# Moving the side work of an attention layer to other slots of a four-engine schedule, with 64-row score tiles

## The chip, the cores and the metric

One core of a Trainium2 chip runs the whole layer in one launch. The metric is the device time of one execution in microseconds; less is better. PE or TensorE is the matmul engine, PEld its weight loads, DVE is VectorE, ACT is ScalarE, POOL is GpSimd, SP is SyncE, which here only issues DMAs.

## What is computed

```
x: (8, 512, 128)                                   # batches, tokens, channels; 16 heads of 8 channels
q, k, v = x @ wq.T + bq, x @ wk.T + bk, x @ wv.T + bv        # per head
q, k = rope(q), rope(k)
att = softmax(where(causal, q @ k.T / sqrt(8), -1e10))
x1 = layernorm(x + (att @ v) @ wp.T + bp)
xq, xs = mx_quantize(x1)      # blocks of 32 channels, scale = max|block| / 7.5, values rounded to an FP6 grid
wq, ws = mx_quantize(weight)
x2 = layernorm(x1 + (xq * xs) @ (wq * ws).T + bias)          # the result
```

## The kernel before

Everything is for one batch at a time, B = 8 batches of T = 512 tokens. The 16 heads are worked off in NG = 4 groups of 4 heads, and a group in SLOTS = 10 units, so a batch has 40 **slots**, written (g, k): group g, unit k. All of it is unrolled, and each engine's program is written out by its own loop over the same slots (`body(b, par)` in `pe`, `act`, `dve`, `gp`), tied together with semaphores. The order in each engine's queue is the program's order; nothing is reordered by a scheduler.

In every slot of batch b the engines do this:

- TensorE: `score_unit` (L629, L633, L635) makes scores with tokens on the rows, on 64 contraction rows, for a group that lies two groups ahead (group g+2 of b, or g-2 of batch b+1), into one of three banks `max_ps`; it waits until the row maxima of the unit three banks ago are taken. `softmax_bank` (L653) makes the transposed scores less the row maximum of group g, into one of two banks `exp_ps`; it waits until the exponential two slots ago is done. In certain slots `value_part` (L674) multiplies the previous group's probabilities with v. `VALUES_AT` says in which.
- VectorE: `row_maxima` (L1144) over the bank that the score unit filled; at unit 9 of a group `split_maxima` (L1164, L1168).
- ScalarE: the exponential (L955) of the slot.
- GpSimd: at each odd k the causal mask (L1514) on the last two banks of probabilities.

So 320 exponentials in all, and the first one of each batch marks its start below. Around this stands the side work, in the slots that the tables `MISC` (TensorE, with its row-maximum copies on ScalarE), `ACT_AT`, `DVE_AT` and `POOL_AT` name. In a slot an engine does its regular work first and then the side work. The chains are:

- q and k of batch b+2 (batches 0 to 5 do this, `has_front`): TensorE projects (`q`, `k` in `MISC`, L589), ScalarE copies two halves swapped (`q_swap`, `k_swap`, L927), VectorE multiplies by the cosine (`q_cos`, `k_cos`, L1123), GpSimd multiplies by the sine and adds (`sin` L532, `sum` L537), ScalarE takes the bf16 high part (`hi`, L936), GpSimd subtracts it (`rest`, L542), ScalarE takes the middle part (`mid`, L940), GpSimd the low part (`lo`, L547), and SyncE writes the parts to DRAM (`write_parts`) and stacks them back later (`stack`).
- Row maxima: `max` in `MISC` turns the split maxima of a group (L706), ScalarE copies them (L948), SyncE sends them as two small DMAs (`send_max_rows`), and `softmax_bank` of that group's unit 0 waits for these.
- y: `value_part` ends, ScalarE copies it (`y_copy`, L961), TensorE turns it (`y`, L582), VectorE divides (`y_norm`, L1178, L1181), TensorE turns it back (`y_back`), ScalarE copies (L917), TensorE projects (`project`, L596), VectorE adds the residual (`add1`, L1188) that GpSimd gave its bias (`bias1`, L1523).
- First norm of batch b-1: `stats1`, `moments1` on VectorE (L1194, L1201), `deviation1` on GpSimd (L1527, L1529), `shift1` on VectorE (L1207), four tiles `norm1` on ScalarE (L972).
- Quantization: `block_scales` on VectorE, `over_scales` on GpSimd (L554), `half_ulp` on ScalarE (L966), `step_down` on GpSimd (L566), `binades` on VectorE (L1231, L1234), `round_add`, `round_sub`, `dequantize` on GpSimd (L570, L574, L560), then `xd` on TensorE (L582), its copy on ScalarE (L917), `linear` on TensorE (L596), `add2` on VectorE (L1188), which needs `bias2` of GpSimd (L1536).
- Second norm of batch b-2: `stats2`, `moments2`, `deviation2`, `shift2`, `norm2`, the same engines and lines as the first.

The misc results share two PSUM banks in turn. The last batch has no batch behind it: there VectorE does the quantization of b-1 (`quantize_last`), and after its slots a tail in half tiles finishes the batch itself.

SyncE has one queue, in `body` of `sync`; it waits at each DMA for what it needs, so one late wait holds back all DMAs behind it.

## Time and profile before

| | us |
|---|---|
| median of 3 runs (430.25 to 436.64) | 434.65 |
| the profiled execution | 434.68 |
| its span, first to last instruction | 433.0 |
| TensorE busy | 370.2 (85%) |
| VectorE busy | 328.3 (76%) |
| ScalarE busy | 274.2 (63%) |
| GpSimd busy | 238.7 (55%) |
| mean granted TensorE clock | 0.872 |

The busy time of TensorE is the union of its overlapping matmuls. A granted clock of 1.00 is 2.4 GHz, 0.50 is 1.2 GHz; a mean between the two says how the time was divided between them. "Idle before, and who ended it" stands in square brackets in the timeline's rows.

### The profile page before, as it was taken

The page shows a single profiled execution, that of the slowest core. Times are in us where ns is not written, and L with a number is a line of the kernel's source. Part 1 is how long each engine was busy: PE and PEld are TensorE (multiplying, and loading weights), DVE is VectorE, ACT ScalarE, POOL GpSimd, SP SyncE. Part 2 cuts the span into 40 slices and gives each one's busy share as a digit, 9 for nine tenths or more (in the row PEclk, how much of TensorE's full clock was granted, in tenths as well). Part 3 has the DMA queues.
Part 4 walks back from the last instruction along what each step waited for, and adds up shares of the span by engine and source line. Part 5 has one row for each costly group of instructions (what it writes and reads, how often), then busy time and mean ns, then how long its engine had stood idle before and what let it go on. Part 6 is the DMA issues. An engine that isn't in the chain of part 4 may idle for free.

```text
span 433.0 us, 9735 instructions
## 1 busy us (share of the span) xinstructions
PE 370.2 (85%) x3650; PEld 189.5 (44%) x3650; DVE 328.3 (76%) x827; ACT 274.2 (63%) x528; POOL 238.7 (55%) x321
## 2 busy tenths in 40 slices
PE   5889898889887997989877997979977999778753
PEld 1345444344453545354444544544544555432332
DVE  5875988679867796859867696859967798783575
ACT  3754876578568675669567685578657577755521
POOL 3582754367846476646946377556854375334421
PEclk9885899699988897869987798869988899995995
DMA  7514830743064401723064300733045100010000
GB/s 249 169 57 138 176 106 2 173 76 100 2 164 86 123 4 58 160 46 110 2 165 85 108 17 5 184 63 123 3 122 103 51 2 3 2 51 2 4 23 24
DMA packets 27331, 33.99 MB, mean 79 GB/s; under 512 B 3120, under 2 KB 24336, under 8 KB 25936
## 3 DMA queue, kind: packets, MB, share of 16 engines
q1 hardware_dynamic: 26276, 32.25, 29.3%
q10 hardware_dynamic: 1008, 1.12, 0.8%
q8 instruction: 29, 0.48, 0.5%
q14 instruction: 18, 0.15, 0.1%
HBM read 18.15 MB, written 14.68 MB: 76 GB/s over the span
## 4 chain that ended last, share of the span: by engine, by line
PE 37%; DVE 29%; POOL 15%; ACT 10%; issue 5%; DMA 3%; POOLq 0%; ACTq 0%; DVEq 0%
DVE rowmax L1144 13%; PE max_ps L629 8%; PE misc L596 5%; PE val_ps L674 5%; PE misc L582 4%; PE exp_ps L653 4%; PE misc L589 3%; ACT prob L955 3%; PE max_ps L633 2%; DVE stats L1194 2%; POOL rstd L1529 2%; DVE nmr L1207 2%; POOL xq L566 2%; ACT y_raw L961 2%; POOL rot_b L542 2%
## 5 line engine op out<-in xcount | busy, mean ns | idle before, releaser
L1144 DVE TENSOR_REDUCE rowmax<-max_ps 128x1 f32<-128x384 f32 (+2 forms) x448 | 216.7, 529 | 69.9 <-PE max_ps L635 69.2
L955 ACT ACTIVATE prob<-exp_ps 128x512 f32<-128x512 f32 x320 | 184.1, 593 | 85.9 <-PE exp_ps L653 84.2
L1514 POOL TENSOR_SCALAR_AFFINE_SELECT prob<-prob 128x512 f32<-128x512 f32 (+1 forms) x160 | 87.7, 549 | 133.4 <-ACT prob L955 133.3
L653 PE MATMUL exp_ps<-qs,ks 64*128 64x384 bf16 (+3 forms) x512 | 133.3, 327 | 11.1 <-ACT prob L955 11.1
L629 PE MATMUL max_ps<-ks,qs 64*128 64x384 bf16 (+3 forms) x512 | 126.0, 325 | 6.7 <-DVE rowmax L1144 4.8
L674 PE MATMUL val_ps<-prob,val 128*32 128x256 f32 (+1 forms) x1488 | 103.3, 366 | 0.0
L633 PE MATMUL max_ps<-causal_bf,sides_bf 64*128 64x256 bf16 (+1 forms) x320 | 83.5, 267 | 0.0
L629 PEld LDWEIGHTS max_ps<-ks,qs 64*128 64x128 bf16 x512 | 35.3, 97 | 92.5 <-DVE rowmax L1144 46.6
L635 PE MATMUL max_ps<-causal_bf,sides_bf 64*128 64x128 bf16 (+1 forms) x320 | 68.9, 218 | 0.0
L653 PEld LDWEIGHTS exp_ps<-qs,ks 64*128 64x128 bf16 x512 | 34.9, 97 | 22.2 <-ACT prob L955 15.7
L674 PEld LDWEIGHTS val_ps<-prob,val 128*32 128x32 f32 x1488 | 31.8, 110 | 24.8 <-issue 19.5
L635 PEld LDWEIGHTS max_ps<-causal_bf,sides_bf 64*128 64x128 bf16 x320 | 32.5, 103 | 17.3 <-issue 5.6
L633 PEld LDWEIGHTS max_ps<-causal_bf,sides_bf 64*128 64x128 bf16 x320 | 31.8, 101 | 8.5 <-issue 1.0
L582 PE MATMUL misc<-tab,y_raw 128*128 128x128 f32 x60 | 11.4, 320 | 21.7 <-ACT y_raw L961 21.6
L972 ACT ACTIVATE x<-x,nmr,rstd 128x128 f32<-128x128 f32 x48 | 23.3, 485 | 7.1 <-DVE nmr L1207 7.1
L927 ACT ACTIVATE rot_b<-misc,bcol 64x512 f32<-64x512 f32 x32 | 21.8, 682 | 7.3 <-PE misc L589 6.8
L589 PE MATMUL misc<-xT,wT 128*128 128x512 f32 x32 | 21.0, 747 | 3.9 <-DVE rot_a L1123 1.6
L547 POOL TENSOR_TENSOR part<-rot_b,part 128x512 bf16<-128x512 f32 x14 | 16.1, 1154 | 6.8 <-ACT part L940 6.8
L537 POOL TENSOR_TENSOR rot_a<-rot_a,rot_b 128x512 f32<-128x512 f32 x14 | 17.7, 1267 | 1.7 <-DVE rot_a L1123 1.3
L582 PEld LDWEIGHTS misc<-tab,y_raw 128*128 128x128 f32 x60 | 7.2, 156 | 25.5 <-ACT y_raw L961 25.5
L532 POOL TENSOR_TENSOR rot_b<-rot_b,tab 128x512 f32<-128x512 f32 x14 | 17.8, 1272 | 0.8 <-ACT rot_b L927 0.8
L940 ACT ACTIVATE part<-rot_b 128x512 bf16<-128x512 f32 x16 | 9.9, 623 | 12.3 <-POOL rot_b L542 12.1
(164 smaller groups left out, 436.1 us busy)
## 6 DMA issues: line engine op xcount, KB each, us to landing
qs<-q_parts SPq DMA_DIRECT2D x14, 384.0 KB
ks<-k_parts SPq DMA_DIRECT2D x14, 384.0 KB, 6.2
q_parts<-part SPq DMA_DIRECT2D x8, 384.0 KB, 2.6
k_parts<-part SPq DMA_DIRECT2D x8, 384.0 KB, 2.6
q_parts<-part SPq DMA_DIRECT2D x8, 256.0 KB, 2.9
k_parts<-part SPq DMA_DIRECT2D x8, 256.0 KB, 2.9
x_res<-x SPq DMA_DIRECT2D x8, 256.0 KB, 3.0
xT<-xT SPq DMA_DIRECT2D x7, 256.0 KB, 3.1
```

The costliest lines, as they stand in the source:

```text
L582: last = nc.tensor.transpose(use.ps[:, i * P:(i + 1) * P], src(i), ident)
L589: nc.tensor.matmul(use.ps[:, :], wT[:, w, :], xT[par][:, :], start=True, stop=True)\
L629: nc.tensor.matmul(bank[:, at:at + width], qs[par][half(s), p, i * P:width], ks[par][half(s), p, 0:width], start=at == 0, stop=False, skip ...
L633: nc.tensor.matmul(diagonal, sides_bf[rows, 0, :], causal_bf[rows, 0, 0:w, :], start=False, stop=False, skip_group_check=True)
L635: nc.tensor.matmul(diagonal[:, :, 64:P], sides_bf[rows, 1, :], causal_bf[rows, 1, 0:w, 64:P], start=False, stop=True, skip_group_check=Tru ...
L653: last = nc.tensor.matmul(exp_ps[k % 2][:, at:at + T - j * P], ks[par][half(s), p, j * P:(j + 1) * P], qs[par][half(s), p, j * P:T], start ...
L674: last = nc.tensor.matmul(val_ps[32 * c:32 * c + VW, at:at + width], value_columns(par, j, g, c), pr, start=starts, stop=j == 2 and g in ( ...
L927: last = nc.scalar.activation(rot_b[to:to + 64, which, :], use.ps[at:at + 64, :], ACT.Identity, bias=bcol[at:at + 64, which:which + 1])
L955: nc.scalar.activation(prob[g % 2][:, k, :], exp_ps[k % 2][:, :], ACT.Exp, scale=EXP_SCALE).then_inc(exp_done, 1)
L972: one = nc.scalar.activation(h[:, i, :], h[:, i, :], ACT.Identity, bias=nmr[:, which, i:i + 1], scale=rstd[:, which, i:i + 1])
L1144: return V.tensor_reduce(to, scores, X, ALU.max)
L1514: G.affine_select(out=at, in_=at, compare_op=ALU.is_ge, fill=0.0, base=0, pattern=pattern, channel_multiplier=-1).then_inc(masked, 1)
```

## The change

The tables get other slots, and one DMA another place in SyncE's queue. The slots that the text below speaks of:

| what | engine | before | after |
|---|---|---|---|
| q, k | TensorE | (0,2), (1,4) | (0,0), (1,4) |
| max | TensorE, ScalarE | (0,3), (1,2), (2,3), (3,3) | (0,3), (1,5), (2,2), (3,1) |
| y, after y_copy | TensorE, ScalarE | (0,8) after (0,7); (3,6) after (3,5) | (0,8) after (0,6); (3,7) after (3,5) |
| v, xd, linear | TensorE | (2,7), (3,5), (3,8) | (2,9), (3,6), (3,8) |
| k_swap, k_cos, k_sum | ScalarE, VectorE, GpSimd | (1,5)+(1,6), (2,1), (2,1) | (1,4)+(1,6), (1,7), (2,1) |
| k_hi, k_rest, k_mid, k_lo | ScalarE, GpSimd | (2,3), (3,3), (3,4), (3,6) | (2,4), (2,4), (3,1), (3,1) |
| add1, stats1, moments1 | VectorE | (1,4), (1,5), (1,6) | (1,3), (1,3), (1,4) |
| deviation1, shift1, norm1 | GpSimd, VectorE, ScalarE | (1,6), (1,8), from (1,9) | (0,9), (1,7), from (1,7) |
| block_scales, over_scales, half_ulp | | (2,3), (2,4), (2,5) | (2,3), (2,3), (2,7) |
| step_down, binades, round, dequantize | | (2,6), (2,7), (2,8), (3,0) | (2,4), (2,9), (2,9), (2,9) |
| bias2, add2 | GpSimd, VectorE | (3,2), (3,9) | (3,2), (3,8) |
| shift2, norm2 | VectorE, ScalarE | (0,5), (0,5) (0,6) (0,9) (1,0) | (0,6), (0,7) (1,2) (1,3) (1,6) |
| last batch: half_ulp_last, quantize_last | ScalarE, VectorE | (2,2), (2,0)+(2,2) | (2,3), (2,4)+(3,1) |

```diff
-                   "k_rest": (3, 3), "k_lo": (3, 6), "step_down": (2, 6),
-                   "round_add": (2, 8), "round_sub": (2, 8), "dequantize": (3, 0), "bias2": (3, 2)}
+                  "over_scales": (2, 3), "k_rest": (2, 4), "k_lo": (3, 1), "step_down": (2, 4), "round_add": (2, 9), "round_sub": (2, 9),
+                  "dequantize": (2, 9), "bias2": (3, 2)}
...
-                     {0: A, 1: B1, 4: C1, 5: D1, 6: E1}, {0: A, 1: B1, 2: C1, 3: D1, 4: E1})
+                     {1: [(0, 0, 2)], 2: [(0, 2, 4)], 3: [(1, 1, 3)], 5: [(1, 3, 4), (3, 3, 4)], 7: [(2, 2, 4)]},
+                     {0: [(0, 0, 2)], 1: [(0, 2, 4)], 2: [(1, 1, 3)], 4: [(1, 3, 4), (3, 3, 4)], 5: [(2, 2, 4)]})
...
         def has_front(b):
-            return not is_at(b, B - 2, B - 1)
+            return not is_at(b, B - 2, B - 1, B)
...
             def body(b, par):
-                if has_front(b) and not is_at(b, 0):
-                    load_x(sp, b + 2, par, misc_use(b - 1, "v"))
                 if not is_at(b, 0, B - 1):
                     stack(sp, b + 1, 1 - par, 0)
...
                 if not is_at(b, B - 1):
                     send_max_rows(sp, b + 1, 0, misc_use(b, "max", 3), 1 - par)
+                if has_front(b + 1):
+                    load_x(sp, b + 3, 1 - par, misc_use(b, "v"))
                 if has_front(b):
                     write_parts(sp, b + 2, 1)
```

In the rows below, each with what it waits for in brackets, the changed kernel's lines have numbers that are 4 lower (L1510 is L1514). First GpSimd in groups 2 and 3 of batch 2, before; L554 is over_scales, L566 step_down, L570 and L574 the rounding, L560 dequantize, L1536 bias2, L542 k_rest, L547 k_lo, L1514 the masks:

```order
L566 TENSOR_TENSOR xq<-xq,mag 128x512 [waits ulp_done]
L1514 AFFINE_SELECT prob<-prob 128x2x256 [waits exp_done,masks_cast]
L570 TENSOR_TENSOR rnd<-xq,mag 128x512 [waits mag_done]
L574 TENSOR_TENSOR rnd<-rnd,mag 128x512 [waits add_done]
L1514 AFFINE_SELECT prob<-prob 128x4x128 [waits exp_done,masks_cast]
L560 TENSOR_TENSOR rnd<-rnd,mxs 128x512 [waits rnd_done]
L1514 AFFINE_SELECT prob<-prob 128x2x128 [waits exp_done,masks_cast]
L1536 TENSOR_TENSOR x_bias<-x,brow 128x512 [waits mv2_done,x1_done]
L1514 AFFINE_SELECT prob<-prob 128x2x128 [waits exp_done,masks_cast]
L542 TENSOR_TENSOR rot_b<-rot_a,part 128x512 [waits hi_done]
L1514 AFFINE_SELECT prob<-prob 128x2x256 [waits exp_done,masks_cast]
L547 TENSOR_TENSOR part<-rot_b,part 128x512 [waits mid_done]
```

The same place after:

```order
L538 TENSOR_TENSOR rot_b<-rot_a,part 128x512 [waits hi_done]
L562 TENSOR_TENSOR xq<-xq,mag 128x512 [waits ulp_done]
L1510 AFFINE_SELECT prob<-prob 128x2x256 [waits exp_done,masks_cast] x2
L1510 AFFINE_SELECT prob<-prob 128x4x128 [waits exp_done,masks_cast]
L566 TENSOR_TENSOR rnd<-xq,mag 128x512 [waits mag_done]
L570 TENSOR_TENSOR rnd<-rnd,mag 128x512 [waits add_done]
L556 TENSOR_TENSOR rnd<-rnd,mxs 128x512 [waits rnd_done]
L1510 AFFINE_SELECT prob<-prob 128x2x128 [waits exp_done,masks_cast]
L543 TENSOR_TENSOR part<-rot_b,part 128x512 [waits mid_done]
L1532 TENSOR_TENSOR x_bias<-x,brow 128x512 [waits mv2_done,x1_done]
```

k_rest (L542, now L538) has moved from behind the whole quantization to ahead of step_down, and three masks stand in one run behind step_down.

ScalarE at the same place (groups 2 and 3 of batch 1), before; L966 is half_ulp, L955 the exponentials, L948 the maxima, L940 k_mid, L961 the y copy:

```order
L966 ACTIVATE mag<-xq 128x512
L955 ACTIVATE prob<-exp_ps 128x512 x8
L948 ACTIVATE maxrow<-misc 32x128
L955 ACTIVATE prob<-exp_ps 128x512
L940 ACTIVATE part<-rot_b 128x512
L955 ACTIVATE prob<-exp_ps 128x512
L961 ACTIVATE y_raw<-val_ps 128x512
```

After:

```order
L962 ACTIVATE mag<-xq 128x512
L951 ACTIVATE prob<-exp_ps 128x512 x4
L944 ACTIVATE maxrow<-misc 32x128
L936 ACTIVATE part<-rot_b 128x512
L951 ACTIVATE prob<-exp_ps 128x512 x4
L957 ACTIVATE y_raw<-val_ps 128x512
```

k_mid (L940, now L936) stands four exponentials ahead of the y copy instead of one, right behind the copy of the maxima.

GpSimd at the end of group 0 and in group 1 of batch 2, before; L537 is q_sum, L542 q_rest, L547 q_lo, L1527 and L1529 deviation1:

```order
L537 TENSOR_TENSOR rot_a<-rot_a,rot_b 128x512 [waits sine_done,misc_free0]
L1514 AFFINE_SELECT prob<-prob 128x2x256 [waits exp_done,masks_cast]
L1514 AFFINE_SELECT prob<-prob 128x4x128 [waits exp_done,masks_cast]
L542 TENSOR_TENSOR rot_b<-rot_a,part 128x512 [waits hi_done]
L1514 AFFINE_SELECT prob<-prob 128x2x128 [waits exp_done,masks_cast] x2
L547 TENSOR_TENSOR part<-rot_b,part 128x512 [waits mid_done]
L1514 AFFINE_SELECT prob<-prob 128x2x256 [waits exp_done,masks_cast]
L1527 TENSOR_TENSOR vpe<-mv,eps 128x4 [waits mv1_done]
L1529 TENSOR_TENSOR rstd<-vpe,half 128x4 [waits vpe1_done]
```

After:

```order
L1519 TENSOR_TENSOR x_res<-x_res,brow 128x512 [waits mv1_done,res_loaded,late_in]
L538 TENSOR_TENSOR rot_b<-rot_a,part 128x512 [waits hi_done]
L1510 AFFINE_SELECT prob<-prob 128x4x128 [waits exp_done,masks_cast]
L1523 TENSOR_TENSOR vpe<-mv,eps 128x4 [waits mv1_done]
L1525 TENSOR_TENSOR rstd<-vpe,half 128x4 [waits vpe1_done]
L1510 AFFINE_SELECT prob<-prob 128x2x128 [waits exp_done,masks_cast]
L543 TENSOR_TENSOR part<-rot_b,part 128x512 [waits mid_done]
L1510 AFFINE_SELECT prob<-prob 128x2x128 [waits exp_done,masks_cast]
```

deviation1 (L1523 and L1525 after the change) now stands ahead of two masks and q_lo.

## Rows read from the trace of the kernel before

**Rows 1.** busy time by stretch: batches 1, 3, 4 and 6

```profile
core 0: us, PE busy (x) PEld busy (x) DVE busy (x) ACT busy (x) POOL busy (x), PEclk, DMA share, GB/s
79.00:125.52 46.52, 41.64 (x456) 21.58 (x454) 35.31 (x85) 32.01 (x61) 28.87 (x36) 0.92 0.34 83
...
174.93:222.71 47.78, 42.43 (x452) 22.50 (x448) 37.90 (x97) 33.45 (x67) 30.73 (x39) 0.89 0.33 78
222.71:274.02 51.31, 45.27 (x452) 23.98 (x448) 38.07 (x97) 33.44 (x66) 30.73 (x39) 0.83 0.33 85
...
321.82:364.60 42.78, 38.97 (x448) 21.22 (x444) 35.68 (x96) 28.64 (x59) 21.73 (x32) 0.92 0.25 52
```

**Rows 2.** waits: who for whom, us in total, times, longest

```profile
PE misc L582 <- ACT y_raw L961: 21.6, 14, 2.5
...
ACT part L940 <- POOL rot_b L542: 12.1, 7, 2.3
...
ACT x L972 <- DVE nmr L1207: 7.1, 7, 1.2
...
ACT mag L966 <- DVE xq L554: 2.4, 1, 2.4
```

**Rows 3.** timeline of GpSimd, batch 3, slots (3,0) to (3,4)

```profile
211.72 0.64 POOL L1514 TENSOR_SCALAR_AFFINE_SELECT prob<-prob 128x512 f32<-128x512 f32 x1
212.33 1.05 POOL L560 TENSOR_TENSOR rnd<-rnd,mxs 128x512 f32<-128x512 f32 x1
...
215.31 1.15 POOL L542 TENSOR_TENSOR rot_b<-rot_a,part 128x512 f32<-128x512 f32 x1
```

**Rows 4.** timeline of ScalarE and TensorE at slot (3,4): batches 3, 1 and 5

```profile
216.49 0.63 ACT L940 ACTIVATE part<-rot_b 128x512 bf16<-128x512 f32 x1 [2.25 <-POOL rot_b L542]
...
218.15 0.66 PE L582 MATMUL misc<-tab,y_raw 128*128 128x128 f32 x4 [2.45 <-ACT y_raw L961]
...
120.45 0.86 PE L582 MATMUL misc<-tab,y_raw 128*128 128x128 f32 x4 [2.46 <-ACT y_raw L961]
...
317.20 0.66 PE L582 MATMUL misc<-tab,y_raw 128*128 128x128 f32 x4 [2.47 <-ACT y_raw L961]
```

**Rows 5.** timeline of ScalarE and TensorE, batch 3, slots (0,5) to (0,8)

```profile
182.53 0.49 ACT L972 ACTIVATE x<-x,nmr,rstd 128x128 f32<-128x128 f32 x1 [1.15 <-DVE nmr L1207]
...
183.56 0.39 PE L653 MATMUL exp_ps<-qs,ks 64*128 64x256 bf16 x2 [0.94 <-ACT prob L955]
184.91 0.66 PE L582 MATMUL misc<-tab,y_raw 128*128 128x128 f32 x4 [0.96 <-ACT y_raw L961]
```

**Rows 6.** busy time by stretch, behind a stall and in a full stretch

```profile
169.08:175.38 6.30, 6.30 (x42) 4.34 (x42) 3.20 (x7) 2.95 (x6) 2.21 (x4) 0.50 0.54 168
...
204.00:214.00 10.00, 9.42 (x128) 4.95 (x127) 9.24 (x23) 6.96 (x14) 8.29 (x11) 1.00 0.01 2
```

**Rows 7.** groups of instructions, GpSimd: busy us, mean ns

```profile
L570 POOL TENSOR_TENSOR rnd<-xq,mag 128x512 f32<-128x512 f32 x6 | 7.6, 1272 | 5.0 <-DVE mag L1234 5.0
```

**Rows 8.** timeline of VectorE, batch 3, slots (1,3) and (1,4)

```profile
193.23 0.76 DVE L1144 TENSOR_REDUCE rowmax<-max_ps 128x1 f32<-128x384 f32 x2 [1.68 <-PE max_ps L635]
193.91 0.68 DVE L1188 TENSOR_TENSOR x<-misc,x_res 128x512 f32<-128x512 f32 x1
```

**Rows 9.** line L1207 (ns min/median/max), and VectorE and GpSimd around 181.6

```profile
L1207 DVE SCALAR_TENSOR_TENSOR nmr<-mv,rstd x14: 181/584/865, 101.0 to 407.2; 128x4 f32<-128x4 f32 x14
...
181.63 0.86 DVE L1207 SCALAR_TENSOR_TENSOR nmr<-mv,rstd 128x4 f32<-128x4 f32 x1
...
181.20 1.28 POOL L532 TENSOR_TENSOR rot_b<-rot_b,tab 128x512 f32<-128x512 f32 x1
```

**Rows 10.** batch 0: issue of xT, its landing time, start of q on TensorE

```profile
36.33 0.36 SPq L411 DMA_DIRECT2D xT<-xT  x1
...
DMA to landing us min/median/max: 2.4/3.1/4.5
...
39.72 2.07 PE L589 MATMUL misc<-xT,wT 128*128 128x512 f32 x2
```

30 lines of the change are left out of this document (12 added, 18 removed), and 1 row of the table VALUES_AT.

## The prediction

> **What bounds the kernel now.** I read the totals first: TensorE is busy 85% of the span, VectorE 76%, ScalarE 63%, GpSimd 55%, so no engine is full and the order of the work matters. Then I cut the span at the first exponential of each batch, 40 exponentials apart, and asked for busy times by stretch [rows 1]. Batches 1 to 5, which also make q and k for a later batch, run from 79.00 to 321.82: 242.8 us together, 48.6 on average, from 46.5 (batch 1) to 51.3 (batch 4). Batch 6, which makes no q and k, takes 42.8. The last batch and a tail follow, up to 433. In the same rows TensorE's busy time plus its idle time is the length, and its busy time holds a part that is only there because the granted clock stood at 0.5 for some of the stretch: with mean clock c, a share 2(1-c) of the time ran at 1.2 GHz, and half of that would have been saved at 2.4. Batch 3: 42.43 - 0.11 x 47.78 = 37.2 us of work at full clock. In the same way batch 1 gives 37.9, batch 4 36.5, and batch 6, without q and k, 38.97 - 0.08 x 42.78 = 35.5. So a batch is 37.2 us of TensorE work, plus its idle time (5.35 us in batch 3), plus the loss by the clock (5.3 us in batch 3, 8.7 in batch 4). VectorE has nearly as much to do, 37.9 us in batch 3, at a clock that does not change. The change can only touch the second and third part, and can't go below VectorE's 37.9.
>
> **Where the idle time is.** The list of waits [rows 2] names it: TensorE waits 21.6 us for copies of y (L961); ScalarE waits 12.1 us in 7 pieces for GpSimd's L542 before the middle part of k, 7.1 us in 7 pieces for VectorE's L1207 before the second norm. The timeline of batch 3 shows how.
>
> Stall K, at slot (3,4) (group 3, unit 4). GpSimd does dequantize (L560), the bias (L1536) and only then the rest of k (L542), until 216.46 [rows 3]. ScalarE reaches the middle part of k (L940) at 214.25 and sits 2.25 us; the exponential and the y copy stand behind it in its queue. TensorE has gone on to y (L582) and stands still for 2.45 us [rows 4]. It comes five times, once in each of batches 1 to 5, with 2.45 to 2.47 us; the first and the last stand beside it.
>
> Stall N, at (0,5): ScalarE waits 1.15 us for L1207 of the same slot, TensorE 0.94 us for ScalarE, and straight after it 0.96 us for the y copy of (0,7), since y is turned at (0,8), one slot behind its copy [rows 5].
>
> The clock: in the 6.3 us from 169.08, right behind stall K of batch 2, the granted clock is 0.50 with TensorE busy all the time (6.30 of 6.30 us), while it was 1.00 over the 10 us of 204 to 214 with 9.42 us busy [rows 6]. Idle TensorE is followed by the 1.2 GHz level. The Trainium skill says so too (TensorE: Matmul & The Clock Gate, "What's actually happening": activity releases the throttle, an idle spell brings it back). By that rule alone the whole loss by the clock could go with the long idle spells, which is rival E; batch 6, without stall K and still at 0.92, speaks against it.
>
> **The change, part by part.** No instruction is added or dropped; the 40 slots keep their scores, exponentials and masks, and the other work changes places.
>
> *K front.* k_rest goes from (3,3), behind bias_x1, to (2,4), ahead of step_down; k_mid from (3,4) to (3,1), k_lo from (3,6) to (3,1). Between GpSimd's L542 and ScalarE's L940 there are now seven slots. Stall K goes: 2.45 us of TensorE idle time per batch. What is late next there is dequantize. GpSimd now waits at step_down (2,4) for half_ulp, which ScalarE does at (2,7). From the end of half_ulp it has 1.27 (step_down) + 3 x 0.64 (masks of units 5, 7, 9) + 1.27 + 1.27 + 1.05 and some gaps, 7.0 us (GpSimd's operations with two 128x512 inputs take 1.27, dequantize 1.05, a mask 0.64) [rows 3, 7]. TensorE wants the result at (3,6), nine slots after that exponential, less its lead of up to two slots (it has two banks of scores ahead of ScalarE): seven to eight slots of 1.08 us (43.3 / 40, below), 7.6 to 8.7 us, less the 0.6 us of half_ulp. A near tie: I put 0.4 us.
>
> *Second norm.* shift2 stands at (0,6), the first L972 at (0,7), one slot on instead of none: the 0.94 goes. *y.* The copy is at (0,6) and y stays at (0,8); in group 3 y moves from (3,6) to (3,7) behind a copy at (3,5): the 0.96 goes. Together 1.9 us. The value pieces end earlier or later with them (the last piece of group 3 at 5 instead of 4), same matmuls, no cost.
>
> *First norm and projection.* add1 and stats1 move up to (1,3), moments1 to (1,4). VectorE waited 1.68 us there for TensorE, which was in the projection [rows 8]; now the addition (0.68 us) and the statistics fall into that wait. In exchange shift1 comes to (1,7), behind k_cos in the same slot (0.7 us, as the addition of [rows 8], which has the same size), and the first L972 to (1,7) too: this rebuilds stall N's pattern once. L1207 itself works on 4 columns, and takes 181 ns at best, 584 in the median, 865 at most [rows 9]: the long one at 181.63 began inside GpSimd's L532 and ended with it. ScalarE can then wait up to 0.7 + 0.87 = 1.6 us less the 0.7 us by which VectorE may start its slot earlier, 0.9 us, of which TensorE with its lead feels about half: 0.4 us. The Trainium skill has this as a rule (SBUF — State Buffer, "Who interferes with whom": VectorE operations with two SBUF inputs, or in a two-port mode, and GpSimd exclude each other for a whole instruction). It speaks against this change, which packs GpSimd's work into unbroken runs at (1,4) to (2,1) and (2,7) to (3,5), just where shift1 and binades stand. By it the two shifts and binades of a batch could each be held for most of an operation of 1.27 us, which by itself would add up to 3 us a batch and 15 us in all, and the forecast would be 421. The rows show 0.4 us (median) to 0.7 us (longest) over the shortest case, and that much is in them already before the change, so the sum has nothing for it but the 0.4 above.
>
> *deviation1 at (0,9)* waits for moments1 at (1,4): GpSimd stands still for five slots, with the masks of units (1,1), (1,3) and q_lo behind it. It then has 1.3 + 0.4 + 1.15 + 0.4 us until mask (1,3), whose first reader on TensorE is (2,1), over six slots on; k_sum ends about 9 us after, k_hi is wanted at (2,4), ten slots on. Hidden.
>
> *max rows, x load.* max of (1,5) instead of (1,2) leaves the small DMA three slots less before (2,0); it has five slots left, 5.4 us less TensorE's lead. I put nothing, and the price if that fails is the rest of a landing, bounded by the 2.4 us of the shortest one of xT in [rows 10]. load_x moves ahead of write_parts, so that q, wanted two slots sooner, finds its xT. In batch 0 it is the other way: q is now at (0,0), and its xT is issued at 36.33 with 2.4 to 4.5 us to landing; TensorE gets there two slots before its 39.72 of now [rows 10]. Three slots' worth of scores come behind it: +1.5 us once, between 0 (they catch up) and 2.2.
>
> **The sum for a batch with q and k.** Idle: 5.35 - 2.45 - 1.90 = 1.0 left, + 0.4 + 0.4, + 1.5 because VectorE now has 37.9 us of work in about 43 and will often be the last. That makes 3.3. I take the extra 1.5 from batch 6, the nearest rows: it has 35.7 us of VectorE work in 42.8 and still 3.8 us of TensorE idle time. Clock: I take 0.935, between the 0.92 of batches 1 and 6 and the 1.00 of the full-clock stretches, 2.8 us. Length 37.2 + 3.3 + 2.8 = 43.3; five of them 216.5 instead of 242.8: -26.3 us. Batch 6 has stall N and y too, -2.0. The last batch loses part of ScalarE's wait for VectorE's quantization, whose norm comes a slot earlier and half_ulp a slot later, -1.5. Batch 0: +1.5. Tail unchanged. Sum -28.3. The profiled execution took 434.68 us around a span of 433.0, and the median of the runs is 434.65: 434.7 - 28.3 = 406.4 us.
>
> Bounds: at the share of VectorE in the full-clock stretch, 9.24 of 10 us [rows 6], a batch takes 37.9 / 0.924 = 41.0 us: 434.7 - 5 x 7.6 - 2 = 395. With all idle time back in another place and the clock as now, it is 434.
>
> **Rivals.**
> A. VectorE and GpSimd become the bound. For it: 92% VectorE in the full-clock stretch, and GpSimd's long runs. Against it: in that stretch TensorE still had 94%. A batch would take 45.5: 434.7 - 5 x 3.1 - 1 = 418.
> B. The clock stays as it is, because short idle spells in groups 0 and 1 are enough to lower it: 37.2 + 3.3 + 5.3 = 45.8, so 420. For it: batch 6 has no stall K and still loses 3.4 us by the clock. The Trainium skill speaks for it as well (same page, "A second HAM failure mode: psum-queue depth-cycling": short idle spells between groups of matmuls keep the clock swinging).
> C. The stall only moves: dequantize is 2 to 3 us late at (3,6), TensorE idles at L582 for xd as it did for y, the clock falls in the same place. 48 us a batch: 431. Against it: the 7.0 us against 7 to 8.
> D. Slower: GpSimd's queue. Its two waits (deviation1 at (0,9), step_down at (2,4)) hold masks back; work behind them is 11 us after half_ulp up to bias_x1 and mask (3,3). If that run is so late that xd, then add2 at (3,8), which needs bias_x1, and the value pieces of the next (0,0) wait too, TensorE idles at three places. It decides from about 7 us more idle time per batch than in my sum: 50.5 us a batch, 444.
>
> E. The clock's loss goes entirely: batches run at VectorE's pace of 41.0 us: 395. For it: 1.00 over the full stretch [rows 6]. Against it: batch 6.
>
> **How the numbers follow.** Forecast 0.55, A 0.17, B 0.10, C 0.08, D 0.05, E 0.05. The forecast's own range is 396 to 417 (a batch of 41.3 to 45.4); A and B reach to 424, half of C lies above; 395 to 427 leaves out under 2 in 10. What a measurement here tells from no change is 2%, 8.7 us: faster is under 426. That is the forecast, E, and nearly all of A and of B: 0.83. Within 2%: C and the ends of A and B, 0.12. Slower: D, 0.05.
>
> **What would show it.** Right: no wait of ScalarE for L542's successor; TensorE's wait for y copies from 21.6 us to under 6; busy TensorE at about 37.2 plus the clock's part; batches 1 to 5 all within 42 to 45 us; a wait of about 2 us for xT at the start of batch 0; a short wait of L972 at (1,7). Wrong: idle time at L582 for xd, or of L1188 for bias_x1 (C, D); a mean clock in batches 1 to 5 no better than 0.88 (B); VectorE at 95% with TensorE waiting for row maxima (A).

## The result: 376.99 us, and the profile after

| | before | after | forecast |
|---|---|---|---|
| median, us | 434.68 (430.25 to 436.64) | 376.99 (376.36 to 378.24, 4 runs) | 406.4 (395 to 427) |
| ratio to before, 95% interval | | 0.869 (0.862 to 0.876) | 0.935 |
| span of the profiled execution | 433.0 | 374.6 | 404.7 |
| mean granted clock | 0.872 | 0.948 | |

The kernel became 57.7 us faster, twice the 28.3 that I had forecast, and the time lies 18 us below the lower end of my range. More runs of the same kernel, after_again below, gave 377.16 (375.52 to 380.95), ratio 0.879 (0.872 to 0.886). Executions more than 1.5% above the fastest of the same kernel are left out of every ratio in this document, while medians and ranges hold them all, so where the two differ the ratio is the one to go by.

The totals of the page, after. Line numbers are those of before less 4.

```profile
PE 334.4 (89%) x3650; PEld 174.9 (47%) x3650; DVE 324.6 (87%) x827; ACT 270.9 (72%) x528; POOL 240.1 (64%) x321
...
PEclk9895588999999999999999999999999999999985
```

Same instructions, and TensorE is busy 334.4 us instead of 370.2: that part of its work is not gone, it runs at the higher clock. VectorE now has nearly as large a share of the span as TensorE.

Busy time by stretch, cut at the first exponential of each batch as in [rows 1]: batches 0, 1, 3, 4, 6, 7 and the tail; the last row is all of the span in which the clock never leaves 1.00.

```profile
core 0: us, PE busy (x) PEld busy (x) DVE busy (x) ACT busy (x) POOL busy (x), PEclk, DMA share, GB/s
38.39:82.45 44.06, 37.80 (x380) 18.26 (x384) 36.82 (x84) 28.99 (x55) 22.28 (x30) 0.84 0.49 127
82.45:121.64 39.19, 38.10 (x456) 20.46 (x455) 35.16 (x87) 31.39 (x62) 28.99 (x36) 1.00 0.38 93
...
160.91:200.18 39.27, 37.44 (x452) 20.28 (x448) 37.13 (x97) 32.72 (x66) 30.84 (x39) 1.00 0.41 103
200.18:239.43 39.25, 37.43 (x452) 20.27 (x448) 37.11 (x97) 32.72 (x67) 30.83 (x39) 1.00 0.45 104
...
278.69:314.77 36.08, 34.87 (x448) 19.50 (x444) 34.59 (x95) 28.30 (x58) 21.52 (x31) 1.00 0.29 63
314.77:349.40 34.63, 31.60 (x387) 15.42 (x383) 28.38 (x81) 26.63 (x52) 18.43 (x29) 1.00 0.07 18
349.40:374.60 25.20, 12.40 (x74) 6.71 (x66) 16.25 (x57) 5.86 (x15) 6.36 (x12) 0.77 0.08 22
...
59.43:363.22 303.79, 283.37 (x3406) 151.35 (x3398) 278.28 (x729) 237.34 (x469) 209.01 (x276) 1.00 0.34 83
```

The same stretches of before that [rows 1] did not hold: batch 0 and the last batch.

```profile
37.87:79.00 41.13, 36.78 (x380) 18.00 (x384) 35.46 (x85) 28.82 (x55) 22.10 (x30) 0.87 0.48 124
364.60:408.00 43.40, 36.10 (x380) 16.00 (x382) 29.16 (x83) 26.27 (x51) 17.19 (x29) 0.88 0.05 14
```

The reader is to see three things. Batches 1 to 5 last 39.2 to 39.3 us, all alike, where they were 46.5 to 51.3. TensorE's busy time in batches 2 to 5 is 37.4 us, close to the 37.2 of work at full clock that I had worked out, with nothing on top for the clock. And its idle time is 39.27 - 37.44 = 1.83 us in batch 3 (1.09 in batch 1), where VectorE is busy 37.13 of 39.27 us, 94.5%.

With length = work at full clock + idle time + what the clock costs (half of the time at 1.2 GHz), as in the prediction:

| | length before → after | work | idle | clock | forecast of the length |
|---|---|---|---|---|---|
| start, to the first exponential | 37.9 → 38.4 | | | | 0 |
| batch 0 | 41.1 → 44.1 | -0.9 | +1.9 | +1.9 | +1.5 |
| batches 1 to 5 together | 242.8 → 196.2 | +1.6 | -19.0 | -29.2 | -26.3 |
| batch 6 | 42.8 → 36.1 | -0.5 | -2.6 | -3.6 | -2.0 |
| last batch | 43.4 → 34.6 | +0.6 | -4.3 | -5.1 | -1.5 |
| tail | 24.9 → 25.2 | | | | 0 |

The last batch is the largest saving for its size, and by this split 36.0 of the 58.4 us are the clock's (29.2 + 3.6 + 5.1 - 1.9). The split is bookkeeping: half of the time at 1.2 GHz is what the same matmuls would have saved at 2.4, and filler_before below shows that less comes back when the clock alone is mended.

The waits after, who for whom, us in total, times, longest:

```profile
ACT prob L951 <- PE exp_ps L649: 42.1, 89, 1.4
...
POOL vpe L1523 <- DVE mv L1197: 24.5, 9, 4.9
DVE rowmax L1140 <- PE max_ps L631: 22.5, 36, 2.3
...
ACT x L968 <- DVE nmr L1203: 6.0, 10, 1.2
...
PEld misc L578 <- POOL rnd L556: 2.6, 6, 0.4
PEld misc L578 <- ACT y_raw L957: 2.5, 8, 0.4
```

Against [rows 2]: ScalarE's 12.1 us for the rest of k are gone from the list, and TensorE's 21.6 us for the copies of y are gone too; its weight loads wait 2.5 us for them, where they had waited 25.5. GpSimd waited 10.6 us for the moments before (1.15 a time in batches 1 to 5) and waits 24.5 now: deviation1 at (0,9) stands still for 2.83 us in each of batches 2 to 5.

The timeline of batch 3 at the three places of the prediction: k_mid (L936, stall K's place), xd, the near tie (L556, L578), then L1203 at (1,7), and the two idle spells of TensorE over 0.4 us that are left in the batch.

```profile
191.69 0.61 ACT L936 ACTIVATE part<-rot_b 128x512 bf16<-128x512 f32 x1
...
194.44 1.05 POOL L556 TENSOR_TENSOR rnd<-rnd,mxs 128x512 f32<-128x512 f32 x1
...
195.54 0.66 PE L578 MATMUL misc<-tab,rnd 128*128 128x128 f32 x4 [0.20 <-POOL rnd L556]
...
180.05 0.49 ACT L968 ACTIVATE x<-x,nmr,rstd 128x128 f32<-128x128 f32 x1 [0.42 <-DVE nmr L1203]
...
169.89 0.37 PE L625 MATMUL max_ps<-ks,qs 64*128 64x512 bf16 x1 [0.66 <-DVE rowmax L1140]
172.56 0.39 PE L625 MATMUL max_ps<-ks,qs 64*128 64x512 bf16 x1 [0.51 <-DVE rowmax L1140]
```

k_mid has no bracket: its input was there. xd makes TensorE wait 0.20 us (0.4 forecast). Both remaining idle spells of TensorE end with VectorE's row maxima. In this batch TensorE waits for VectorE and no longer for a hand-off of the side work; what holds VectorE up just before the first of the two spells is shown in the last section.

### The profile page after: what moved, and what is told of

It reads as the page before. It is cut to its first block, busy times and chain, and to the rows that moved or that the text cites. A ratio compares the mean times of both kernels' runs of the same rounds, so it can differ in the third digit from the quotient of the medians.

```text
span 374.6 us, 9735 instructions
## 1 busy us (share of the span) xinstructions
PE 334.4 (89%) x3650; PEld 174.9 (47%) x3650; DVE 324.6 (87%) x827; ACT 270.9 (72%) x528; POOL 240.1 (64%) x321
## 4 chain that ended last, share of the span: by engine, by line
DVE 33%; PE 29%; POOL 15%; ACT 11%; issue 8%; DMA 4%; POOLq 0%; ACTq 0%
DVE rowmax L1140 19%; PE val_ps L670 6%; ACT prob L951 6%; PE max_ps L625 5%; POOL prob L1510 5%; PE exp_ps L649 3%; PE misc L585 3%; PE misc L592 3%; DVE stats L1190 2%; POOL rnd L570 2%; POOL rot_b L528 2%; POOL rnd L566 2%; POOL rnd L556 2%; DMA prob<-picks 2%; PE max_ps L629 1%
## 5 line engine op out<-in xcount | busy, mean ns | idle before, releaser
L1140 DVE TENSOR_REDUCE rowmax<-max_ps 128x1 f32<-128x384 f32 (+2 forms) x448 | 212.3, 526 | 23.4 <-PE max_ps L631 22.5
L625 PE MATMUL max_ps<-ks,qs 64*128 64x384 bf16 (+3 forms) x512 | 118.3, 309 | 13.3 <-DVE rowmax L1140 10.7
L649 PE MATMUL exp_ps<-qs,ks 64*128 64x128 bf16 (+3 forms) x512 | 123.6, 306 | 3.6 <-ACT prob L951 3.5
L1510 POOL TENSOR_SCALAR_AFFINE_SELECT prob<-prob 128x512 f32<-128x512 f32 (+1 forms) x160 | 88.4, 565 | 55.4 <-ACT prob L951 55.2
L670 PE MATMUL val_ps<-prob,val 128*32 128x256 f32 (+1 forms) x1488 | 99.7, 355 | 0.0
L629 PE MATMUL max_ps<-causal_bf,sides_bf 64*128 64x256 bf16 (+1 forms) x320 | 79.4, 255 | 0.0
L625 PEld LDWEIGHTS max_ps<-ks,qs 64*128 64x128 bf16 x512 | 35.0, 95 | 88.6 <-issue 51.3
L631 PE MATMUL max_ps<-causal_bf,sides_bf 64*128 64x128 bf16 (+1 forms) x320 | 66.0, 210 | 0.0
L631 PEld LDWEIGHTS max_ps<-causal_bf,sides_bf 64*128 64x128 bf16 x320 | 30.6, 97 | 12.2 <-issue 1.1
L629 PEld LDWEIGHTS max_ps<-causal_bf,sides_bf 64*128 64x128 bf16 x320 | 30.6, 97 | 7.1 <-issue 1.3
L923 ACT ACTIVATE rot_b<-misc,bcol 64x512 f32<-64x512 f32 x32 | 21.8, 682 | 12.1 <-PE misc L585 11.7
L1523 POOL TENSOR_TENSOR vpe<-mv,eps 128x4 f32<-128x4 f32 x14 | 2.8, 202 | 24.5 <-DVE mv L1197 24.5
L538 POOL TENSOR_TENSOR rot_b<-rot_a,part 128x512 f32<-128x512 f32 x14 | 16.2, 1157 | 1.0 <-ACT part L932 1.0
L1525 POOL TENSOR_TENSOR rstd<-vpe,half 128x4 f32<-128x4 f32 x14 | 14.3, 1021 | 1.1
```

Source lines behind the costliest of these rows:

```text
L625: nc.tensor.matmul(bank[:, at:at + width], qs[par][half(s), p, i * P:width], ks[par][half(s), p, 0:width], start=at == 0, stop=False, skip ...
L629: nc.tensor.matmul(diagonal, sides_bf[rows, 0, :], causal_bf[rows, 0, 0:w, :], start=False, stop=False, skip_group_check=True)
L631: nc.tensor.matmul(diagonal[:, :, 64:P], sides_bf[rows, 1, :], causal_bf[rows, 1, 0:w, 64:P], start=False, stop=True, skip_group_check=Tru ...
L649: last = nc.tensor.matmul(exp_ps[k % 2][:, at:at + T - j * P], ks[par][half(s), p, j * P:(j + 1) * P], qs[par][half(s), p, j * P:T], start ...
L670: last = nc.tensor.matmul(val_ps[32 * c:32 * c + VW, at:at + width], value_columns(par, j, g, c), pr, start=starts, stop=j == 2 and g in ( ...
L923: last = nc.scalar.activation(rot_b[to:to + 64, which, :], use.ps[at:at + 64, :], ACT.Identity, bias=bcol[at:at + 64, which:which + 1])
```

## Experiments

Each is either the kernel before with a part of the change, or the changed kernel with a part of it undone or with something added. Slots not named stay; the diffs show the tables' entries alone. Ratios are to the kernel before, measured in the same set of runs, with a 95% interval.

| run | what | median (range), us | ratio |
|---|---|---|---|
| k_front_only | before + stall K's move | 426.78 (422.94 to 429.82) | 0.977 (0.966 to 0.988) |
| norm2_y_only | before + second norm and y | 410.92 (405.71 to 412.25) | 0.944 (0.933 to 0.955) |
| three_stalls_only | before + both | 393.81 (391.93 to 395.61) | 0.911 (0.899 to 0.923) |
| filler_before | before + idle matmuls in the waits | 419.20 (416.33 to 421.05) | 0.966 (0.956 to 0.976) |
| k_front_undone | after, k late again | 407.62 (402.26 to 413.41) | 0.929 (0.919 to 0.939) |
| norm2_y_undone | after, second norm and y copy as before | 398.34 (395.51 to 400.77) | 0.923 (0.911 to 0.935) |
| norm2_y_undone_filled | the same + idle matmuls | 388.19 (387.30 to 393.16) | 0.890 (0.883 to 0.897) |
| norm1_undone | after, first norm as before | 396.33 (390.49 to 397.01) | 0.911 (0.889 to 0.933) |
| quantization_undone | after, quantization as before | 386.40 (385.77 to 387.71) | 0.887 (0.881 to 0.893) |
| last_undone | after, last batch's entries as before | 379.70 (377.69 to 384.08) | 0.871 (0.860 to 0.882) |
| q_two_later | after, q at (0,2) | 379.46 (374.07 to 383.19) | 0.870 (0.853 to 0.887) |
| q_later_in_batch_0 | the same in batch 0 alone | 378.30 (376.63 to 380.60) | 0.868 (0.861 to 0.875) |
| fill_before_batch_0 | after + 8 idle matmuls ahead of batch 0 | 376.38 (374.76 to 379.00) | |
| fill_batch_0_too | the same + 2 in each of 15 slots of batch 0 | 380.05 (372.74 to 387.54) | |
| fill_both_ends | idle matmuls ahead of batch 0 and in the last | 376.45 (374.73 to 380.06) | 0.878 (0.870 to 0.885) |
| after_again | the changed kernel itself, more runs | 377.16 (375.52 to 380.95) | 0.879 (0.872 to 0.886) |

Three parts of the change stand in no run by themselves: the other places of the value pieces (`VALUES_AT`), the other slots of the row maxima, and the earlier place of the x load in SyncE's queue.

### Parts of the change alone

**k_front_only**

```diff
-"k_mid": (3, 4)    "k_rest": (3, 3), "k_lo": (3, 6)
+"k_mid": (3, 1)    "k_rest": (2, 5), "k_lo": (3, 1)
```

> The kernel before with one part of the change alone: k_rest at (2,5), k_mid and k_lo at (3,1), so that stall K goes. Theory 1 (an idle spell of TensorE costs its own length and then a stretch at 1.2 GHz): 5 x 2.45 us of idle time plus 5 x 3.4 us of clock loss (6.8 us at half clock behind each stall K), so about 405 us, mean clock in batches 1 to 5 about 0.94. Theory 2 (the clock is low for the density of the work, not for the stalls): 5 x 2.45 alone, about 422 us, clock as before. Theory 3 (the wait only moves to the next late thing): within 2% of before.

Measured: 7 us faster by the medians, 10 by the ratio, whose interval reaches from 5 to 15 us. Neither theory holds (405 and 422 us): stalls N and y were left, and the clock kept falling behind them. Its batches 1 to 5 take 46.25 us on average. The stretch of batch 3:

```profile
170.94:217.45 46.51, 41.42 (x452) 21.73 (x456) 37.77 (x97) 33.67 (x65) 30.65 (x40) 0.93 0.35 87
```

Taking stall K away alone gives 10 us, and the same move is worth 26 in the finished kernel (k_front_undone, below), both by the ratios. Idle time is still 5.1 us here: the other waits took the freed time. 6.8 us of the batch still run at 1.2 GHz, behind stalls N and y. Its last batch, which has no stall K at all, took 50.2 us in the profiled execution with 29 us at 1.2 GHz, against 43.4 before; part of what was won in the middle was lost there. That execution, 429.8 us, is one of the two long ones of four; the others took 422.9 and 423.9.

**norm2_y_only**

```diff
-"shift2": (0, 5)    "norm2": [(0, 5), (0, 6), (0, 9), (1, 0)]    "y_copy": [(3, 5), (0, 7)]    ((3, 6), "y")
+"shift2": (0, 6)    "norm2": [(0, 7), (1, 2), (1, 3), (1, 6)]    "y_copy": [(3, 5), (0, 6)]    ((3, 7), "y")
```

> The kernel before with shift2 at (0,6), norm2 at (0,7), (1,2), (1,3), (1,6), the y copy at (0,6), and y of group 3 at (3,7); stall K stays. Theory 1: 1.9 us of idle time and 3.4 us of clock loss in each of 6 batches, about 403 us. Theory 2: idle time alone, 423 us.

Measured: 23 us faster, between the two theories (403 and 423). The batches no longer agree with each other: 42.4 us for batch 3, with 0.6 us at 1.2 GHz, and 48.4 us for batch 4, with 6.8. Batch 4, and what stands in it:

```profile
212.70:261.06 48.36, 41.60 (x456) 21.39 (x448) 37.34 (x97) 33.38 (x66) 30.70 (x39) 0.93 0.37 94
```

```profile
218.15 1.63 PE L589 MATMUL misc<-xT,wT 128*128 128x512 f32 x2 [3.80 <-DMA xT<-xT]
```

TensorE waits 3.80 us there for the x of q, and 6.5 us in all in batches 1, 2 and 4, where the kernel before waited 0.7 and the changed one 0.3. The x load still has its old place in SyncE's queue here. So the gain of this part without that wait would likely be larger than 23. Even so the two short waits at (0,5) and (0,8), 1.9 us a batch, held more of the time than the long one: 0.944 (0.933 to 0.955) against 0.977 (0.966 to 0.988).

**three_stalls_only** is both edits together.

> The kernel before with both parts together (k front, and second norm with the y copies), nothing else of the change. If the two savings simply add (7 and 23 us measured alone): 404 us. If TensorE's clock is the link between them, so that with either left in the clock still falls and only with both gone it stays at 1.00: batches 1 to 5 at about 41 us, 385 to 390 us in all. What is then left to the 377 us of the change belongs to the rest of it (first norm, quantization, last batch).

Measured: 40 us faster by the medians and 39 by the ratio, where the parts alone gave 7 and 23 by the medians, 10 and 24 by the ratios; 385 to 390 us were expected if the clock stayed up throughout. Batches 3 and 4 and the last one:

```profile
161.45:203.68 42.23, 39.74 (x452) 20.55 (x454) 37.17 (x97) 33.53 (x65) 30.67 (x39) 0.96 0.40 96
203.68:244.72 41.04, 38.37 (x452) 20.12 (x455) 37.02 (x96) 33.51 (x65) 30.64 (x39) 1.00 0.41 99
323.60:369.18 45.58, 40.48 (x387) 17.90 (x390) 30.22 (x85) 26.33 (x51) 18.62 (x29) 0.76 0.05 13
```

With all three stalls away the clock stays at 1.00 in nearly every batch, and a batch takes 41. Whether the gain is more than the sum of its parts is not shown: 39 against 34 us lies within the three intervals, and the waits for x in norm2_y_only (6.5 us in its profile) would make up the difference by themselves. What is shown is the clock: with either part alone each of batches 1 to 5 has time at 1.2 GHz (0.6 to 10.2 us), with both only one of them has. The difference between batches 3 and 4 is one such spell behind the same idle gap; TensorE's rows with brackets at that place in both:

```profile
192.83 0.39 PE L629 MATMUL max_ps<-ks,qs 64*128 64x512 bf16 x1 [1.02 <-DVE rowmax L1144]
...
235.07 0.39 PE L629 MATMUL max_ps<-ks,qs 64*128 64x512 bf16 x1 [1.02 <-DVE rowmax L1144]
```

Right behind the first gap the clock is at half:

```profile
193.60:197.01 3.41, 3.40 (x36) 1.30 (x32) 3.05 (x7) 1.93 (x4) 3.40 (x5) 0.50 0.00 0
```

Behind the second it stays at 1.00. The same instructions, the same gap of 1.02 us, and once the clock falls and once it doesn't.

### The clock by itself

**filler_before** leaves every wait of the kernel before and lets TensorE multiply for nothing (into the bank that the next result will overwrite) while it waits for a copy of y: 10 matmuls at (3,6) of batches 1 to 5 and 4 at (0,8).

```diff
+use.take(pe)
+for _ in range((10 if 0 < b < B - 2 else 0) if y == 0 else 4):
+    nc.tensor.matmul(use.ps[:, :], ident_bf[:, :],
+                     causal_bf[:, :, :, :].rearrange("p a w c -> p (a w c)"), start=True, stop=True)
 pe.wait_ge(y_copied, 2 * b + y + 1)
```

> The kernel before, nothing moved; TensorE only multiplies the identity with a constant tile into the free misc bank while it waits for the y copy, 10 times at (3,6) of batches 1 to 5 and 4 times at (0,8) of batches 1 to 7 (results overwritten). No wait goes away. Theory 1: the clock stays at 1.00 behind stall K and mostly behind (0,8), so up to 5.9 us in each of five batches come back: 405 to 415 us. Theory 2: no gain, 435 to 440 us.

Measured: 14.7 us faster, without any wait removed, by more work; 405 to 415 us were expected. Batch 3:

```profile
170.14:215.49 45.35, 41.52 (x464) 21.37 (x469) 37.69 (x97) 33.43 (x65) 30.76 (x40) 1.00 0.36 90
```

The clock is 1.00 through batches 1 to 6; the busy time holds some 4 us of idle matmuls. So the loss by the clock comes from TensorE's idle spells and can be had back without touching their cause. Batches 1 to 6 took 285.6 us together before and take 267.4 here, 18.2 us less, where half of their time at 1.2 GHz makes 32.8 us. The rest did not come back: by the split used above TensorE's work at full clock grew by 22.7 us in these batches, by the idle matmuls, and its idle time fell by 8.2 only. How much of that is idle matmuls that end late, and how much waits that the slower TensorE had run inside of, is not shown; its waits for x alone went from 0.7 to 3.0 us.

**norm2_y_undone** and **norm2_y_undone_filled**: the changed kernel with the short waits brought back, then with 4 idle matmuls in the wait at (0,8), with the code of filler_before.

```diff
-"shift2": (0, 6)    "norm2": [(0, 7), (1, 2), (1, 3), (1, 6)]    "y_copy": [(3, 5), (0, 6)]
+"shift2": (0, 5)    "norm2": [(0, 5), (0, 6), (0, 9), (1, 0)]    "y_copy": [(3, 5), (0, 7)]
```

> The changed kernel with shift2 at (0,5), norm2 at (0,5), (0,6), (0,9), (1,0) and the first y copy at (0,7) again. Idle time alone: 6 x 1.9 = 11 us more, 388 us, clock still 1.00. With a fall of the clock behind it, as in the kernel before: 6 x 5.3 = 32 us more, 409 us.

> The kernel of norm2_y_undone (398 us), waits and order the same, but TensorE fills the wait for the y copy at (0,8) with 4 multiplications of constants whose results are overwritten. Theory (idle time is cheap, the fall of the clock behind it is what costs): the clock stays at 1.00 in batches 1 to 6, which then take 39.3 + 0.8 = 40.1 us: 381 to 383 us in all. Rival (the waits themselves delay VectorE and ScalarE, the clock is a side effect): 395 to 400 us.

Measured: 21 us and 11 us slower than the changed kernel. The first lies between its two sums (388 and 409). The second, expected at 381 to 383, lies between its theory and the rival's 395 to 400: the clock did stay at 1.00, but a batch took 41.1 us and not 40.1. TensorE's rows with brackets in batch 4 of norm2_y_undone, and the stretch of that batch:

```profile
214.36 0.39 PE L649 MATMUL exp_ps<-qs,ks 64*128 64x256 bf16 x2 [1.02 <-ACT prob L951]
215.72 1.12 PE L578 MATMUL misc<-tab,y_raw 128*128 128x128 f32 x4 [0.97 <-ACT y_raw L957]
```

```profile
206.37:250.58 44.21, 41.57 (x452) 22.47 (x448) 37.44 (x97) 32.92 (x66) 31.00 (x39) 0.88 0.38 92
```

The same batch of norm2_y_undone_filled:

```profile
203.47:244.57 41.10, 39.02 (x456) 20.70 (x452) 36.73 (x97) 32.89 (x66) 30.86 (x39) 1.00 0.42 99
```

Stalls N and y are back as [rows 5] had them. With the clock held they cost 41.10 - 39.26 = 1.84 us a batch, idle matmuls included, near the 1.9 that I had put on them. Without the filling batches 2 to 5 take 42.4 to 44.2: the clock puts another 1.3 to 3.1 us on top. This is the plainest reading of the case: the same waits, and two prices, their length and what the clock adds behind them.

### Parts of the change undone

**k_front_undone**

```diff
-"k_mid": (3, 1)    "k_rest": (2, 4), "k_lo": (3, 1)
+"k_mid": (3, 4)    "k_rest": (3, 3), "k_lo": (3, 6)
```

> The changed kernel with that part taken back: k_rest (3,3), k_mid (3,4), k_lo (3,6). Theory 1: stall K is back once in each of batches 0 to 5, each with idle time of about 2.5 us and a stretch at half clock behind it: 377 + 6 x 5.9 = 412 us at most, 400 if the idle spell is shorter than before. Theory 2: 377 + 6 x 2.5 = 392 us with the clock still at 1.00.

Measured: 31 us slower than the changed kernel by the medians (26 by the ratios), theory 1 in size (400 to 412 us), by a longer stall and a shorter spell at 1.2 GHz than it had. Its wait, and its batch 3:

```profile
ACT part L936 <- POOL rot_b L538: 24.1, 6, 4.6
```

```profile
170.85:215.14 44.29, 39.32 (x452) 21.47 (x448) 37.30 (x97) 32.68 (x67) 30.90 (x39) 0.96 0.37 92
```

The stall is not the one of before. GpSimd now has the masks, the rounding, dequantize and bias2 ahead of the rest of k, and ScalarE waits 4.6 us instead of 2.25. A batch is 5.0 us longer, 3.1 by idle time and 1.7 by the clock. So the early place of k_rest is worth more with the other moves than without them, and this run overstates what it gave to the kernel before.

**norm1_undone**

```diff
-"norm1": [(1, 7), (1, 9), (2, 0), (2, 1)]    "add1": (1, 3), "stats1": (1, 3), "moments1": (1, 4)    "shift1": (1, 7)    "deviation1": (0, 9)
+"norm1": [(1, 9), (2, 0), (2, 1), (2, 2)]    "add1": (1, 4), "stats1": (1, 5), "moments1": (1, 6)    "shift1": (1, 8)    "deviation1": (1, 6)
```

> The changed kernel with add1 (1,4), stats1 (1,5), moments1 (1,6), deviation1 (1,6), shift1 (1,8) and norm1 from (1,9) again; k_cos stays at (1,7). If the early addition and statistics fill a wait of VectorE that is now the bound: about 1.5 us more in each of 6 batches, 386 us. If this part is worth nothing, or GpSimd's wait at (0,9) costs as much as it brings: 375 to 378 us.

Measured: 19 us slower by the medians, 18 by the ratios, about twice the 9 us of the larger estimate. Batches 2 and 4, and TensorE's longest idle spell in batch 4 with what VectorE does ahead of it:

```profile
122.63:166.54 43.91, 40.21 (x452) 21.53 (x448) 37.67 (x97) 33.30 (x66) 31.02 (x39) 0.92 0.37 93
208.97:249.91 40.94, 37.34 (x452) 20.16 (x448) 37.37 (x97) 33.00 (x66) 30.99 (x39) 1.00 0.41 100
```

```profile
231.20 0.39 PE L625 MATMUL max_ps<-ks,qs 64*128 64x512 bf16 x1 [1.75 <-DVE rowmax L1140]
229.96 0.58 DVE L1203 SCALAR_TENSOR_TENSOR nmr<-mv,rstd 128x4 f32<-128x4 f32 x1 [1.33 <-POOL rstd L1525]
```

VectorE's L1203 waits 1.33 us there for GpSimd's deviation1, and its row maxima stand behind it. At full clock that is 1.7 us a batch; in batch 2 the clock fell behind the same gap, and once before it behind one of 0.51 us, and it was 4.6. I had valued this part of the change at nothing but a better use of VectorE's wait. But this wait too is one that the kernel before hardly had (0.3 us at most): there GpSimd did the sine of k behind deviation1, and here it does it ahead. So this run overstates the part for the kernel before, as k_front_undone does.

**quantization_undone**

```diff
-"half_ulp": (2, 7)    "binades": (2, 9)    "over_scales": (2, 3), "k_rest": (2, 4)    "step_down": (2, 4), "round_add": (2, 9), "round_sub": (2, 9)    "dequantize": (2, 9)
+"half_ulp": (2, 5)    "binades": (2, 7)    "over_scales": (2, 4), "k_rest": (2, 5)    "step_down": (2, 6), "round_add": (2, 8), "round_sub": (2, 8)    "dequantize": (3, 0)
```

> The changed kernel with over_scales (2,4), half_ulp (2,5), step_down (2,6), binades (2,7), rounding (2,8), dequantize (3,0), k_rest (2,5) again. If the long GpSimd run behind half_ulp is hidden, as I forecast, and the distances bring nothing: 377 us. If the wider distances are worth the 1.7 us per batch that the three stalls leave unexplained (41.0 against 39.3): up to 387 us.

Measured: 9 us slower, as much as the larger estimate, 1.4 us in each of batches 1 to 4 (0.65 of it idle time in batch 4), with the clock at 1.00. Batch 4, and a wait that the changed kernel does not have:

```profile
204.78:245.47 40.69, 38.22 (x452) 20.50 (x448) 37.22 (x97) 32.80 (x67) 30.50 (x39) 1.00 0.41 100
```

```profile
DVE mag L1227 <- POOL xq L562: 8.2, 6, 1.5
```

VectorE does binades one slot behind GpSimd's step_down, and waits up to 1.5 us with the row maxima behind it. In the kernel before, with the same two slots, it waited 0.6 us: the rest comes from k_rest, which stands at (2,5) ahead of step_down here and takes 1.16 us. In the changed kernel the tables show five slots between step_down and binades, but step_down waits for half_ulp at (2,7) and ends only 0.3 us before binades begins (batch 3): the wait is gone, and there is little margin. I had looked at this move for what it might make late (xd) and not for what it took away.

**last_undone** puts half_ulp_last, quantize_last, xd_last, linear_last, norm_last and the biases of the last batch back.

```diff
-"xd_last": (3, 3), "half_ulp_last": (2, 3)    "quantize_last": [(2, 4), (3, 1)], "norm_last": (3, 9)
+"xd_last": (3, 2), "half_ulp_last": (2, 2)    "quantize_last": [(2, 0), (2, 2)], "norm_last": (3, 7)
```

> The changed kernel with the entries of the last batch alone put back (half_ulp_last, quantize_last, norm_last, bias1_last, bias2_last, deviation_last, xd_last, linear_last). The last batch is 8.8 us shorter after the change. If its own entries did that: 4 us of idle time and 4 of clock come back, about 385 us. If the clock alone did it, with what the earlier batches leave: 377 to 379 us.

Measured: the last batch takes 36.85 us instead of 34.63, with 4.5 us idle instead of 3.0 and one spell of 3.4 us at 1.2 GHz, which is 1.7 of the 2.2. The whole time is 2.7 us more, within the scatter.

### The two ends

**q_two_later** and **q_later_in_batch_0**: q back at (0,2), in all batches or in batch 0 alone.

```diff
-MISC = [((0, 0), "q")    "q_swap": [(0, 0), (0, 4)]
+MISC = [((0, 2), "q")    "q_swap": [(0, 2), (0, 4)]
```

> The changed kernel with q at (0,2) and its first swap at (0,2) again. If q at (0,0) only costs the wait for xT and the late scores in batch 0 (batch 0 is 2.9 us longer than before the change): about 374 us, batches 1 to 5 still 39.3. If the early q matters for TensorE in the later batches (0.5 us or more a batch): 377 us or more.

> The changed kernel, but in batch 0 alone q and its first swap stand at (0,2), as before the change; a try for something faster. Batch 0 should go from 44.1 to 42.5 us as in q_two_later, all later batches as in the changed kernel: 375.5 us. If batch 0's length comes from elsewhere: 377 us.

Measured: batch 0 takes 42.5 and 42.35 us, 1.5 to 1.7 less than the 44.06 of the changed kernel's first profile; the batches without a spell at 1.2 GHz keep 39.3. But the unchanged kernel's other profile (after_again) has q at (0,0) and the same length:

```profile
38.82:81.20 42.38, 36.28 (x380) 17.51 (x384) 36.68 (x84) 28.93 (x55) 22.28 (x30) 0.87 0.52 134
```

So these runs don't show that q's place costs anything. In all three profiles TensorE stands still for 1.4 us and then for 1.0 around the end of group 0; in the first profile the second spell is 1.24 us, and these stand at the two:

```profile
50.15 0.63 ACT L932 ACTIVATE part<-rot_a 128x512 bf16<-128x512 f32 x1 [1.28 <-POOL rot_a L533]
52.94 0.61 PE L625 MATMUL max_ps<-ks,qs 64*128 64x512 bf16 x1 [1.24 <-DVE rowmax L1140]
```

ScalarE waits for q_sum, with its exponentials behind it. VectorE has the first step of the weights' quantization (L1343 to L1346, 2.4 us) ahead of its row maxima: the change moved it from (1,4) to (0,9), and the table of slots does not list it. No run moves either back. As a whole neither is faster than the changed kernel: both profiled executions had a spell at 1.2 GHz elsewhere (17 us in the last batch; 3.4 us in batch 2).

**fill_before_batch_0, fill_batch_0_too, fill_both_ends** put idle matmuls ahead of batch 0 (one behind each of the last 8 score units), in its first 15 slots, and in the last batch.

```diff
 score_unit(0, 1, u, 0)
+if u >= 2:
+    hold_clock(1)
```

> The changed kernel with one added multiplication of constants (512 columns, into val_ps, which is free there) behind each of the last 8 score units ahead of batch 0; its results are overwritten. If the half clock from about 28 to 46 us comes from short idle spells in the row of score units there, the clock comes back earlier and batch 0 gets 2 to 4 us shorter: 373 to 375 us. If it doesn't: the added work at half clock costs 8 x 0.4 us at most, 377 to 380 us.

> The same, and two such multiplications in each slot of batch 0 up to (1,4), where value pieces stand in later batches. If batch 0's extra length is the clock (14 us at half clock, some 5 to 7 us of its 44): batch 0 at 38 to 40 us, 371 to 373 us in all. If it is the order of the work there (waits for q's chain on GpSimd with the clock no matter): batch 0 still 43 us or more, 377 to 381 us.

> The changed kernel with the 8 added multiplications ahead of batch 0 and, in the last batch, 4 while TensorE waits at (2,2) for the split maxima and one in each slot from (2,3) to (3,5), where no scores are made any more; all results are overwritten or unused. A try for something faster than the changed kernel. If the last batch's clock falls behind its short waits in some executions (41.3 us in one with 17 us at half clock, 34.6 in others), it now stays: batch 0 at 40.7, the last at 34.6 to 35.5, 372 to 374 us with a narrow spread. If the filling hinders there, or the clock falls for another reason: 376 us or more.

Batch 0 and the last batch of fill_before_batch_0:

```profile
37.19:77.84 40.65, 33.50 (x379) 16.85 (x381) 36.26 (x83) 28.82 (x55) 21.88 (x30) 0.96 0.53 137
310.17:351.49 41.32, 38.23 (x387) 17.39 (x383) 28.35 (x81) 26.69 (x53) 18.43 (x29) 0.79 0.06 15
```

Batch 0 takes 40.65 us with 3.4 us at 1.2 GHz, where it took 44.06 with 14.2 and 42.38 with 11.3. In fill_batch_0_too, with still more idle matmuls, the clock is 1.00 all through batch 0, and it takes 41.83 us, not the 38 to 40 expected: the clock is a part of its length and not all of it. But the last batch, whose instructions are the same as in the changed kernel, took 41.3 us with 17 us at 1.2 GHz, where it had 34.6 and none. What the one end gives the other may take, and the medians (376.4, 380.1, 376.5, where 371 to 375 were expected) don't differ clearly from the 377.0 and 377.2 of the changed kernel. With matmuls filled into the last batch it took 37.1 us at 1.00: held, but at their own price.

**after_again** is the changed kernel unchanged.

> The changed kernel itself once more, on the same chip as the one above, for the comparison: 377 us, and in some of its executions 4 to 7 us more when the clock falls in the last batch.

Batch 2, which has a spell of 3.4 us at 1.2 GHz, and batch 3, which has none:

```profile
120.42:162.09 41.67, 39.17 (x452) 21.40 (x448) 38.22 (x97) 32.89 (x66) 30.88 (x39) 0.96 0.39 98
162.09:201.37 39.28, 37.44 (x452) 20.28 (x448) 37.15 (x97) 32.75 (x67) 30.85 (x39) 1.00 0.42 103
```

This execution took 380.95 us, 4.6 more than the profiled one above, and the spells in batch 2 (+2.4) and batch 6 (6.8 us at 1.2 GHz, +3.4) hold that and more. The one in batch 6 has a cause of its own, a wait that the first profile does not have:

```profile
288.95 0.56 PE L649 MATMUL exp_ps<-qs,ks 64*128 64x512 bf16 x2 [1.55 <-DMA qs<-maxrow]
```

The small DMA with the row maxima of group 1 landed late, and the clock fell behind the 1.55 us. The same wait at (1,0), of 0.3 to 1.6 us, stands in the profiles of eight variants of the changed kernel, seven times in batch 6 and once in batch 1. Over the six executions of after_again the time follows the mean granted clock: 375.5 to 376.2 us at 0.951 to 0.957, 378.2 at 0.948, 380.7 and 381.0 at 0.938 and 0.940. So this kernel's scatter goes with the clock, and a late DMA is one of the idle spells that the clock fell behind.

## Why the prediction was right, and where it was wrong

Right, by its own steps:

- **Stall K, N and y** are gone, at the three places, with the hand-offs as worked out. N and y cost 1.84 us a batch with the clock held (1.9 forecast).
- **TensorE's work**: 37.4 us a batch (37.2 forecast).
- **xd a near tie**: 0.20 us (0.4). **L1203 ahead of the first norm at (1,7)**: ScalarE waits 0.42 us in batch 3 (0.9 feared, 0.4 put for TensorE, which had no gap there). Rival C, the stall that only moves, is out.
- **The moved row maxima**, put at nothing: no wait of TensorE for them shows. The wait at (1,0) of batch 6, none in the first profile and 1.55 us in after_again, belongs to the `max` at (0,3), which the change did not move; the prediction did not have it.
- **deviation1 at (0,9)** makes GpSimd wait 24.5 us in all, 2.83 in batch 3, and no idle spell of TensorE stands behind it. Rival D is out. Of rival A the sign came (VectorE at 94.5%, TensorE waiting for row maxima) and not the price: 39.3 us a batch and not 45.5.

Wrong, by terms of the sum, -28.3 forecast and -58.4 measured between the spans. The difference of 30.1 us:

- **The clock in batches 1 to 5, 14 us of it.** I kept 2.8 us a batch at a mean clock of 0.935, and it was 0. The step that failed is "batch 6, without stall K and still at 0.92, speaks against it". Batch 6 had no stall K, but it had stalls N and y. I had listed them myself, and took them out of its length, but left their clock in. The row that would have said so is in [rows 5]: two idle spells of 0.94 and 0.96 us in a row. norm2_y_undone shows that this pair alone brings 6.8 to 10.2 us at 1.2 GHz into a batch. Rival E had the mechanism and 0.05 of the chance; rival B, that short idle spells are enough to lower the clock, had it right about the kernel before, and the change took those very spells away. The rule of the Trainium skill that I had put beside rival B (TensorE: Matmul & The Clock Gate, "A second HAM failure mode: psum-queue depth-cycling") says the same, that short idle spells between groups of matmuls keep the clock swinging; the spells behind gaps of about 1 us in norm2_y_undone agree with it, and the change that I had weighed by it left fewer such gaps.
- **Idle time in batches 1 to 5, 8 us.** 1.83 us a batch against 3.3. The 1.5 put on VectorE was too much, and so was the floor of 41.0: VectorE goes on at 94.5% where I had allowed it the 92.4% of a stretch that still had hand-offs to wait for, and its busy time is 37.13 us and not the 37.9 read under stalls. A busy share read in a stretch with waits is no bound for one without them. Part of this is the moves beyond the three stalls: with the stalls gone and those left out (three_stalls_only, batch 4) TensorE was idle for 2.67 us. I had valued two of them at nothing, the quantization's (1.4 us a batch by quantization_undone, 0.65 of it idle time) and the first norm's (1.7 by norm1_undone); both runs bring longer waits than the kernel before had, so these are upper sizes.
- **Last batch, 7.3 us, and batch 6, 4.7.** The clock's part of batch 6 and of the last batch (3.6 and 5.1 us) was in no term. last_undone gives 2.2 us to the last batch's own entries (1.5 forecast), 1.7 of it the clock's in one execution; where the rest comes from is not shown.
- **Batch 0, start and tail, 2.2 us the other way.** Batch 0 lost 2.9 us in the first profile (1.5 forecast) and 1.25 in after_again. The step that failed here is the wait of q for its xT: TensorE waited 0.26 us for it, and batch 0 is as long with q at (0,2). In its place the runs show 1.9 us more idle time, most of it at the two spells around the end of group 0, and more time at 1.2 GHz (14.2 us instead of 10.4, 11.3 in after_again). That the forecast lies near the two sizes is luck.
- Against these stand 1.8 us more of TensorE's work in batches 1 to 5 than 5 x 37.2 us.

**The range** failed with the clock term. Its lower end was rival E's time, with a VectorE floor that was no floor and without the clock in batch 6 and the last batch.

**Adding up.** Put into the kernel before, the parts add within the noise: K gave 10 and N with y 24, together 39 by the ratios. Taken out of the changed kernel one at a time, K, N with y, the first norm and the quantization cost 31, 21, 19 and 9 us by the medians, 80 in all, and some 72 without the executions that the ratios leave out. That is more than the 57.7 of the whole, and three of the four runs (all but N with y) bring in a wait that the kernel before did not have at that length.

**What stays open.** Why the clock falls behind one gap and not behind the same gap a batch later (three_stalls_only, batches 3 and 4; after_again, batches 2 and 3; norm1_undone, batches 2 and 4) no run here settles. What the moved value pieces and the earlier x load give was not measured, nor what batch 0's two idle spells cost. So the size of the clock's gain could be bounded before the fact, between none and all of it, but not worked out. How the +0.5 us before batch 0 comes about was not looked into.

## What to carry to other kernels

Price a short idle spell of TensorE twice: by its length, and by the time at 1.2 GHz behind it. When a change takes away the last spells of a stretch, put the clock's whole loss there into the forecast's range, and check in each stretch that speaks against it whether it has spells of its own that the change removes. And where engines hand work to one another in fixed order, look at every hand-off whose neighbours move, not only at those whose wait is long now: one slot apart it is 0.6 us late with one order in front of it and 1.5 with another.

## What the runs showed of the hardware

- The clock stayed at 1.00 for 303.79 us in a row with TensorE busy 93% and, up to the tail, no idle spell over 1.05 us. Yet a gap of 1.02 us in three_stalls_only and a pair of 0.67 and 0.51 us in after_again were each followed by 3.4 us at half clock in one batch, and by none in the next.
- 17 to 29 us at a stretch or in sum at 1.2 GHz in the last batch (k_front_only 29, three_stalls_only 22, fill_before_batch_0 17), none in the changed kernel's first profile: the sparse last batch is worth 34.6 or 41.3 us with the same instructions.
- L1203, on 4 columns, takes 148 ns at best and 946 at most, and the long ones end with GpSimd's operation:

```profile
L1203 DVE SCALAR_TENSOR_TENSOR nmr<-mv,rstd x14: 148/349/946, 101.2 to 350.2; 128x4 f32<-128x4 f32 x14
...
167.78 1.27 POOL L528 TENSOR_TENSOR rot_b<-rot_b,tab 128x512 f32<-128x512 f32 x1
...
168.13 0.94 DVE L1203 SCALAR_TENSOR_TENSOR nmr<-mv,rstd 128x4 f32<-128x4 f32 x1
```

By the Trainium skill (SBUF — State Buffer, "Who interferes with whom") the two exclude each other for a whole instruction, and the row agrees: 167.78 + 1.27 = 169.05 and 168.13 + 0.94 = 169.07. The 3 us a batch that this could have cost did not come, with GpSimd busy 79% of each batch: the median of L1203 fell from 584 to 349 ns. But something of it did. The long L1203 is that of the second norm, 936 to 946 ns in each of batches 2 to 5, and the next row maxima of VectorE are those that TensorE waits for, 0.66 us, at 169.89. In batch 6, where L1203 took 148 ns, TensorE has no idle spell over 0.4 us. That the one makes the other is likely by the order of the rows, and no run takes it apart.
